# A graph layer and a mixture of experts on one core: the shared expert's products from plain float32 operands

## The chip, the cores and the metric

The kernel runs on one core of a Trainium2 chip. The metric is the device time in microseconds (us) of one execution. One number stands for one execution, and the number before is the median of three.

## What is computed

Two layers follow one another on `x` [10000, 1024] in float32. The first is an attention layer over 10000 edges. The second gives every row to two shared experts and to the two best of eight routed ones. Cut to what matters (the second layer, whose first half is the routing stage of the kernel):

```
x  = x + gnn(layernorm(x), W, a, src, dst)           # [10000, 1024]
y  = layernorm(x)
scores = softmax(y @ gate_w + gate_b)                # [10000, 8], the two largest are taken
swiglu(y, w1, b1, w2, b2, w3, b3) = (silu(y @ w1 + b1) * (y @ w2 + b2)) @ w3 + b3
shared = mean over 2 experts of swiglu(y, sw1, sb1, sw2, sb2, sw3, sb3)    # hidden width 64 each
routed = sum over the chosen 2 of 8 of weight * swiglu(y, rw1, rb1, rw2, rb2, rw3, rb3)
x  = x + shared + routed
```

## The kernel before

The rows are worked off in 79 tiles of 128. Each engine has its own instruction stream, written out by hand, and the streams meet only in semaphores. There are three stages: the edges (79 steps, up to about 1098 us of the profile), the routing stage (about 1100 to 1778 us) and the experts (to the end). The change touches the routing stage alone. Products with full accuracy are made there in float32r (a rounded float32 that TensorE takes in one go): each factor is split into a high part and a remainder, and three products, high by high, high by low and low by high, are added up.

All engines run the function `route_step(j, c)`, one call per tile, in a software pipeline: step c works on tiles c-1 to c+5. TensorE's stream in step c is:

1. `shared_up(j, c + 1, 0, UP_FIRST)`: the first 5 of 8 slices of the up product of tile c+1. One product gives both hidden halves of the two shared experts and the gate, 2 x (128 + 8) = 272 columns, into `pu`. Lines L1678 to L1680 are the three products of a slice.
2. `transpose_glu(j, c)` (L1689): the gated values `glu_t` of tile c are turned into `tg`. It waits for VectorE's `glu` of tile c.
3. `transpose_xn(j, c + 2)` (L1662): the normalized rows `xn` of tile c+2 are turned into `tp`, eight transposes.
4. `shared_up(j, c + 1, UP_FIRST, KD)`: the other three slices, and the bias (L1682).
5. in one step of four, `place_rows` (L1646 to L1653): counts the tiles' rows by class of expert pairs, in plain float32 products.
6. `shared_down(j, c)` (L1700): the down product of tile c, 1024 columns in two halves, into `dp`: three products and the bias, eight matmuls. It waits for `gT_lo`.

ScalarE's stream: `gT(c)` (rounds `tg` to `gT_hi`), `xnT(c + 2)` (rounds `tp` to `xnT_hi`, L977), the squares of tile c+3 (L960), gate and tanh of c+1, `exp_of(c + 4)` (L951), `normalize(c + 3)` (L970, writes `xn`), `relu_of(c + 4)` (L955).

VectorE's stream: `shared_out(c - 1)` (L1314, `z_t` = `dp` + `x1` - 1), `glu(c)` (L1292, L1295), `residual(c + 3)` (L1276, L1281, L1285: row sums and the minus mean), `gT(c)` (L1307, remainder `gT_lo`), `xnT(c + 2)` (L1301, remainder `xnT_lo`), `weight(c + 4)` (L1260 to L1266), and once for each group of four tiles `pick`, `classify` (begins at L1338 and waits for the store of the last group's `chosen`), `weigh` and `put_in_list`, one in each of the four steps.

GpSimd's stream: `gather_acc(c + 5)` (L669, an indirect DMA of the edge stage's sums), `power_of(c + 3)` (L711 to L716), an indirect DMA into the class lists (L739), `count`, and `order_weights` (L679 to L687) in the step c = 6 of the group. `normalize` waits for `power_of`.

SyncE's queue issues the other DMAs in program order: the store of `z_t`, the loads of `where_t` and `x_in`, `store_chosen` (it waits for `order_weights`), and the store of `xn` into `normed`.

Group steps are counted here as 0 to 3: in step 0 TensorE places rows and GpSimd counts, in step 1 VectorE writes the places, in step 2 GpSimd orders the weights.

Of the kernel before, what the change touches and what calls it, by code (L numbers as in the profile page):

```python
# [52 lines left out]
UP_FIRST = 5  # L53
LINES = 8
# [42 lines left out]
def build(nc, x, idx, keys, where0, w, a, up, gate_b, b1, b2, dn, ob, out):  # L97
# [19 lines left out]
    with whole:  # L117
# [67 lines left out]
        with tables:  # L185

            first = tile(tables, "first", [P, NE, D], f32r)
            with route:
# [6 lines left out]
                xnT_hi = tile(route, "xnT_hi", [P, 2, KD, P], f32r)  # L195
                shared_hi = tile(route, "shared_hi", [P, D], f32r)
                shared_lo = tile(route, "shared_lo", [P, D], f32r)
# [3 lines left out]
                xnT_lo = tile(route, "xnT_lo", [P, 2, KD, P], f32r)  # L201
                up_b = tile(route, "up_b", [P, 2, P + NE], f32r)
                up_b_raw = x1[0:KB, 0, 0:2 * (P + NE)].rearrange("p (w n) -> p w n", w=2)
                two_ones = tile(route, "two_ones", [P, P], f32r)
                routed_b_raw = x1[:, 0, 2 * (P + NE):2 * (P + NE) + H]
# [4 lines left out]
                gT_hi = tile(route, "gT_hi", [P, P], f32r)  # L210
                gT_lo = tile(route, "gT_lo", [P, P], f32r)
                den = tile(route, "den", [P, 3])
                x_sum = tile(route, "x_sum", [P, 1])
                minus_mean = tile(route, "minus_mean", [P, 2])
                var = tile(route, "var", [P, 2])
                r_std = tile(route, "r_std", [P, 2])
                shift = tile(route, "shift", [P, 2])
# [73 lines left out]
            xnt_done xnhi_ready xnlo_ready up_done tanh_ready glu_ready gt_done ghi_ready glo_ready down_done  # L291
# [86 lines left out]
        def _(sp):  # L378
# [100 lines left out]
            for r in (0, 32):  # L479
                sp.dma_start(up_b_raw[r:r + 1, 0, 0:P], b1[SH:G].unsqueeze(0)).then_inc(S["bias_loaded"], 16)  # L480
                sp.dma_start(up_b_raw[r:r + 1, 1, 0:P], b2[SH:G].unsqueeze(0)).then_inc(S["bias_loaded"], 16)
                sp.dma_start(up_b_raw[r:r + 1, 1, P:P + NE], gate_b.unsqueeze(0)).then_inc(S["bias_loaded"], 16)
                sp.dma_start(down_b_raw[r:r + NS, :], ob[NE:NX, :]).then_inc(S["bias_loaded"], 16)
# [13 lines left out]
            def route_step(j, c):  # L497
# [10 lines left out]
                if is_group(j, c, 6) and not at_end(j + (c - 6) // GROUP):  # L508
                    store_chosen(j + (c - 6) // GROUP)
# [363 lines left out]
        def _(act):  # L873
# [132 lines left out]
            def route_step(j, c):  # L1006
                if is_tile(j, c, TL):
                    gT(j, c)
                if is_tile(j, c + 2, TL):
                    xnT(j, c + 2)  # L1010
# [850 lines left out]
```

## Time and profile before

| | us |
|---|---|
| median of 3 executions | 2444.61 (2443.93 to 2448.34) |
| the profiled execution | 2452.9, its span 2451.2 |

| engine | busy us | share of the span |
|---|---|---|
| TensorE matmul | 2231.5 | 91% |
| VectorE | 1805.2 | 74% |
| GpSimd | 1427.5 | 58% |
| ScalarE | 1300.4 | 53% |

A timeline row gives start and duration in us, engine, line, operation, output and inputs, shapes and count; in brackets stands how long the engine was idle before it and what released it. Matmuls are pipelined, so the time that one takes of the engine is the distance from its start to the next start, not its duration.

### The profile page before, as it was taken

The page shows a single profiled execution, that of the slowest core. Times are in us where ns is not written, and L with a number is a line of the kernel's source. Part 1 is how long each engine was busy: PE and PEld are TensorE (multiplying, and loading weights), DVE is VectorE, ACT ScalarE, POOL GpSimd, SP SyncE. Part 2 cuts the span into 40 slices and gives each one's busy share as a digit, 9 for nine tenths or more (in the row PEclk, how much of TensorE's full clock was granted, in tenths as well). Part 3 has the DMA queues.
Part 4 walks back from the last instruction along what each step waited for, and adds up shares of the span by engine and source line. Part 5 has one row for each costly group of instructions (what it writes and reads, how often), then busy time and mean ns, then how long its engine had stood idle before and what let it go on. Part 6 is the DMA issues. An engine that isn't in the chain of part 4 may idle for free.

```text
span 2451.2 us, 46310 instructions
## 1 busy us (share of the span) xinstructions
PE 2231.5 (91%) x12337; PEld 1897.9 (77%) x12338; DVE 1805.2 (74%) x4960; ACT 1300.4 (53%) x1898; POOL 1427.5 (58%) x1508
## 2 busy tenths in 40 slices
PE   3999999999999999995888888887879999999997
PEld 2888888888888888875777777776668887888886
DVE  8666666666666666636888888887768888888876
ACT  3223232232232232227777777776457777777785
POOL 5555555554555545533555555554458777777785
PEclk9999999999999999997999999998889999999999
DMA  5444544555555656646788887778734688788650
GB/s 197 130 145 128 152 150 132 161 147 147 169 147 160 170 154 162 168 108 214 227 243 249 239 240 237 241 227 267 218 76 97 129 174 170 152 171 165 118 97 6
DMA packets 189493, 409.54 MB, mean 167 GB/s; under 512 B 74874, under 2 KB 92734, under 8 KB 189386
## 3 DMA queue, kind: packets, MB, share of 16 engines
q0 software_dynamic: 83248, 206.89, 35.3%
q1 hardware_dynamic: 105146, 198.00, 25.6%
q10 hardware_dynamic: 1056, 4.19, 0.7%
q14 instruction: 30, 0.25, 0.0%
q8 instruction: 13, 0.21, 0.0%
HBM read 252.97 MB, written 228.91 MB: 197 GB/s over the span
## 4 chain that ended last, share of the span: by engine, by line
PE 58%; DVE 12%; issue 11%; DMA 10%; POOL 5%; ACT 1%; DVEq 1%; POOLq 1%; SPq 0%; ACTq 0%
PE hp L1598 36%; DMA rows_t<-normed,tok_T 6%; PE agg L1616 6%; PE pu L1763 4%; DVE glu_e L1559 2%; PE tp L1752 2%; PE pu L1764 2%; DVE x L1276 2%; DMA normed<-chosen 2%; PE dp L1700 1%; DVE z_t L1314 1%; DMA where_t<-where 1%; DVE sum_t L1515 1%; POOL swap L682 1%; POOL listed L739 1%
## 5 line engine op out<-in xcount | busy, mean ns | idle before, releaser
L1598 PE MATMUL hp<-w_hi,aggT_hi 128*128 128x512 f32 x1264 | 403.6, 400 | 0.0
L1598 PE MATMUL hp<-w_lo,aggT_hi 128*128 128x512 f32 x1264 | 397.5, 396 | 0.0
L1598 PE MATMUL hp<-w_hi,aggT_lo 128*128 128x512 f32 x1264 | 397.2, 395 | 0.0
L1598 PEld LDWEIGHTS hp<-w_hi,aggT_lo 128*128 128x128 f32 x1264 | 237.4, 188 | 57.8
L1598 PEld LDWEIGHTS hp<-w_lo,aggT_hi 128*128 128x128 f32 x1264 | 237.4, 188 | 57.2
L1598 PEld LDWEIGHTS hp<-w_hi,aggT_hi 128*128 128x128 f32 x1264 | 231.9, 188 | 50.6
L852 POOL DMA_INDIRECT out<-sum_t,tok_T x105 | 167.2, 1592 | 113.6 <-DVE sum_t L1515 92.9
L902 ACT ACTIVATE x_e<-dst_rows,affine 128x1024 f32<-128x1024 f32 x79 | 98.4, 1245 | 246.4 <-DVE affine L1204 246.4
L572 POOL DMA_INDIRECT src_rows<-in_x,edge_idx x79 | 93.0, 1178 | 203.9 <-DMA src_keys<-in_keys 190.6
L599 POOL DMA_INDIRECT where<-edge_no_two,first_idx_two x79 | 81.7, 1035 | 215.8 <-DVE first_idx_two L1198 208.3
L669 POOL DMA_INDIRECT acc_t<-acc,where_t x79 | 82.3, 1041 | 211.9 <-DVE minus_mean L1285 133.4
L1678 PE MATMUL pu<-up_hl,xnT_hi 128*128 128x272 f32 x632 | 190.7, 302 | 3.5 <-DVE xnT_lo L1301 3.5
L914 ACT ACTIVATE result<-hp 128x1024 f32<-128x1024 f32 x79 | 80.9, 1024 | 197.2 <-PE hp L1598 197.2
L1680 PE MATMUL pu<-up_hl,xnT_lo 128*128 128x272 f32 x632 | 183.6, 291 | 0.0
L1679 PE MATMUL pu<-up_hl,xnT_hi 128*128 128x272 f32 x632 | 183.6, 290 | 0.0
L1515 DVE SCALAR_TENSOR_TENSOR sum_t<-tg,w_two,sum_t 128x1024 f32<-128x1024 f32 x104 | 133.4, 1283 | 67.1 <-ACT sum_t L1075 66.6
L1616 PEld LDWEIGHTS agg<-same,x_e 128*128 128x128 f32 x1264 | 156.3, 195 | 25.9 <-ACT x_e L902 10.9
L1616 PE MATMUL agg<-same,x_e 128*128 128x128 f32 x1264 | 157.3, 279 | 18.5 <-ACT x_e L902 18.5
L1190 DVE TENSOR_SCALAR of_edge<-where_e_two 128x1 f32<-128x1 int32 x79 | 12.1, 154 | 208.7 <-DMA where_e_two<-where,edge_idx 208.7
L1763 PE MATMUL pu<-up_hl,x_hi 128*128 128x512 f32 x424 | 157.9, 410 | 0.1
L1763 PE MATMUL pu<-pair_up,x_hi 128*128 128x512 f32 x416 | 151.0, 401 | 0.3 <-issue 0.3
L612 POOL DMA_INDIRECT acc<-result,add_idx_two x79 | 128.1, 1621 | 34.2 <-ACT add_idx_two L916 19.4
(247 smaller groups left out, 6336.2 us busy)
## 6 DMA issues: line engine op xcount, KB each, us to landing
acc<-result SPq DMA_DIRECT2D x79, 520.0 KB, 5.1
x_in<-in_x SPq DMA_DIRECT2D x79, 512.0 KB, 5.4
normed<-xn SPq DMA_DIRECT2D x78, 512.0 KB, 4.0
out<-z_t SPq DMA_DIRECT2D x78, 512.0 KB, 7.0
up_raw<-in_up SPq DMA_DIRECT2D x18, 287.0 KB, 5.3
src_keys<-in_keys SPq DMA_DIRECT2D x79, 64.0 KB, 3.0
w_raw<-in_w SPq DMA_DIRECT2D x8, 512.0 KB, 9.2
first<-down_d SPq DMA_DIRECT2D x1, 4096.0 KB, 18.7
```

The costliest lines, as they stand in the source:

```text
L572: pool.indirect_dma_start(out=rows[:, s, :], out_offset=None, in_=x, in_offset=bass.IndirectOffsetOnAxis(ap=edge_idx[s][:, col:col + 1], a ...
L612: pool.indirect_dma_start(out=acc, out_offset=bass.IndirectOffsetOnAxis(ap=add_idx[s][0:n, :], axis=0), in_=result[0:n, s, :], in_offset=N ...
L669: pool.indirect_dma_start(out=acc_t[:, c % 2, :], out_offset=None, in_=acc, in_offset=bass.IndirectOffsetOnAxis(ap=where_t[c % 4][:, :], a ...
L852: pool.indirect_dma_start(out=out, out_offset=bass.IndirectOffsetOnAxis(ap=tok_T[:, t:t + 1], axis=0), in_=sum_t[:, u, :], in_offset=None, ...
L902: act.activation(x_e[:, s, :], dst_rows[:, s, :], ACT.Identity, scale=affine[:, 0:1], bias=affine[:, 1:2]).then_inc(S["xe_ready"], 1)
L1515: dve.scalar_tensor_tensor(out=sum_t[:, u, :], in0=outputs_of(j, c)[1], scalar=w_two[:, c % 4, 1:2], in1=sum_t[:, u, :], op0=ALU.mult, op1 ...
L1598: mm = pe.matmul(out_ap[:, c0:c1], left, right[:, c0:c1], start=s, stop=e)
L1616: pe.matmul(agg[:, d * P:(d + 1) * P], x_e[:, s, d * P:(d + 1) * P], same[:, s, :], start=True, stop=True)
L1678: pe.matmul(to, xnT_hi[:, u, d, :], columns(d, 0), start=d == 0, stop=False)
L1679: pe.matmul(to, xnT_hi[:, u, d, :], columns(d, 1), start=False, stop=False)
L1680: pe.matmul(to, xnT_lo[:, u, d, :], columns(d, 0), start=False, stop=False)
L1763: pe.matmul(pu[:, 0, :], x_hi[:, u, d, :], own, start=d == 0, stop=False, skip_group_check=True)
```

## The change

The up and down products of the shared experts, and the gate, are made from float32 operands that aren't split. `xnT_hi` and `xnT_lo` become one float32 tile `xnT`; ScalarE's copy of `tp` is all that is needed, and VectorE's subtraction is gone. In the same way `gT_hi` and `gT_lo` become `glu_T` with two buffers. The up weights are loaded from the input into `up_sh`, without the 8 unused columns between the halves (264 columns), and the down weights with one DMA into `shared`, in place of four. The biases stay float32r products. In each step 24 float32r products of 272 columns become 8 float32 products of 264, and 6 of 512 columns become 2. `order_weights` and `store_chosen` move from step 6 to step 5 of the group. Code that only renames is left out of this diff:

```
@@ loads (SyncE), before the first routing step
+            for u in range(2):
+                sp.wait_ge(acc_loaded[u], 16)
+            for c0, c1, to in ((SH, W2, 0), (W2 + SH, UP, P)):
+                sp.dma_start(up_sh[:, :, to:to + c1 - c0], up[:, 0:KD * UP].rearrange("p (d n) -> p d n", n=UP)[:, :, c0:c1]
+                             ).then_inc(S["shared_raw"], 16)
...
                 if c == -3:
-                    for l, to in enumerate((shared_hi, shared_lo)):
-                        for i in range(NS):
-                            sp.dma_start(to[i * H:(i + 1) * H, :].bitcast(f32), down_d[NE + i, l, :, :]
-                                         ).then_inc(S["shared_loaded"], 16)
+                    sp.dma_start(shared[:, :], dn[SH:G, :]).then_inc(S["shared_loaded"], 16)
@@ SyncE and GpSimd, route_step
-                if is_group(j, c, 6) and not at_end(j + (c - 6) // GROUP):
-                    store_chosen(j + (c - 6) // GROUP)
+                if is_group(j, c, 5) and not at_end(j + (c - 5) // GROUP):
+                    store_chosen(j + (c - 5) // GROUP)
-                if is_group(j, c, 6) and not at_end(j + (c - 6) // GROUP):
-                    order_weights(j + (c - 6) // GROUP)
+                if is_group(j, c, 5) and not at_end(j + (c - 5) // GROUP):
+                    order_weights(j + (c - 5) // GROUP)
@@ ScalarE
-                act.activation(xnT_hi[:, c % 2, :, :].rearrange("p k e -> p (k e)"), tp[:, :], ACT.Copy
-                               ).then_inc(S["xnhi_ready"], 1)
+                act.activation(xnT[:, c % 2, :, :].rearrange("p k e -> p (k e)"), tp[:, :], ACT.Copy
+                               ).then_inc(S["xnT_ready"], 1)
-                act.activation(gT_hi[:, :], tg[:, HALF:HALF + P], ACT.Copy).then_inc(S["ghi_ready"], 1)
+                act.activation(glu_T[:, c % 2, :], tg[:, HALF:HALF + P], ACT.Copy).then_inc(S["ghi_ready"], 1)
@@ VectorE: the remainders
-            def xnT(j, c):
-                dve.wait_ge(S["xnhi_ready"], j * 4 + (c + 1))
-                dve.tensor_tensor(out=xnT_lo[:, c % 2, :, :].rearrange("p k e -> p (k e)"), in0=tp[:, :],
...
-            def gT(j, c):
-                dve.wait_ge(S["ghi_ready"], j * 4 + (c + 1))
-                dve.tensor_tensor(out=gT_lo[:, :], in0=tg[:, HALF:HALF + P], in1=gT_hi[:, :].bitcast(f32),
...
@@ TensorE, shared_up
-                    pe.wait_ge(S["xnlo_ready"], t + 1)
+                    pe.wait_ge(S["xnT_ready"], t + 1)
+                    if isinstance(j, int) and c == 0:
+                        pe.wait_ge(S["shared_raw"], 32)
...
-                    pe.matmul(to, xnT_hi[:, u, d, :], columns(d, 0), start=d == 0, stop=False)
-                    pe.matmul(to, xnT_hi[:, u, d, :], columns(d, 1), start=False, stop=False)
-                    pe.matmul(to, xnT_lo[:, u, d, :], columns(d, 0), start=False, stop=False)
+                    pe.matmul(to, xnT[:, u, d, :], up_sh[:, d, :], start=d == 0, stop=False)
@@ TensorE, shared_down
-                pe.wait_ge(S["glo_ready"], t + 1)
+                pe.wait_ge(S["ghi_ready"], t + 1)
...
-                for i, (left_, right) in enumerate(((gT_hi, shared_hi), (gT_hi, shared_lo), (gT_lo, shared_hi),
-                                                    (two_ones, down_b))):
+                for i, (left_, right) in enumerate(((glu_T[:, c % 2, :], shared), (two_ones[:, :], down_b))):
```

## Rows read from the trace of the kernel before

**Rows 1.** Busy time by stretch: engines, instructions (x), granted clock, DMA share, GB/s
```profile
1140.21:1692.55 552.34, 475.78 (x3083) 420.71 (x3081) 481.23 (x1339) 428.22 (x640) 301.93 (x490) 1.00 0.79 239
```

**Rows 2.** Timeline: VectorE's first and seventieth shared output (start, us, engine, line)
```profile
1140.21 1.23 DVE L1314 SCALAR_TENSOR_TENSOR z_t<-dp,x 128x1024 f32<-128x1024 f32 x1 [0.64 <-PE dp L1700]
...
1692.55 1.23 DVE L1314 SCALAR_TENSOR_TENSOR z_t<-dp,x 128x1024 f32<-128x1024 f32 x1
```

**Rows 3.** Timeline of TensorE over one routing step and the placing before it
```profile
1422.79 0.59 PE L1646 MATMUL tg<-in_class,earlier_rows 128*128 128x256 f32 x2
...
1424.89 0.62 PE L1700 MATMUL dp<-shared_lo,gT_hi 128*128 128x512 f32 x2
...
1426.28 0.29 PE L1678 MATMUL pu<-up_hl,xnT_hi 128*128 128x272 f32 x1
...
1428.05 0.29 PE L1680 MATMUL pu<-up_hl,xnT_lo 128*128 128x272 f32 x1
1428.39 0.33 PE L1689 MATMUL tg<-ident,glu_t 128*128 128x128 f32 x1
1428.59 1.06 PE L1662 MATMUL tp<-ident,xn 128*128 128x128 f32 x8
1429.41 0.37 PE L1678 MATMUL pu<-up_hl,xnT_hi 128*128 128x272 f32 x1
...
1430.62 0.29 PE L1682 MATMUL pu<-up_b,two_ones 128*128 128x272 f32 x1
1431.43 0.74 PE L1700 MATMUL dp<-shared_hi,gT_hi 128*128 128x512 f32 x2 [0.53 <-DVE gT_lo L1307]
...
1433.41 0.29 PE L1678 MATMUL pu<-up_hl,xnT_hi 128*128 128x272 f32 x1
```

**Rows 4.** Timeline of VectorE in the same step
```profile
1426.60 1.23 DVE L1314 SCALAR_TENSOR_TENSOR z_t<-dp,x 128x1024 f32<-128x1024 f32 x1 [1.07 <-PE dp L1700]
...
1431.03 0.15 DVE L1285 TENSOR_SCALAR minus_mean<-x_sum 128x1 f32<-128x1 f32 x1
1431.10 0.28 DVE L1307 TENSOR_TENSOR gT_lo<-tg,gT_hi 128x128 fp32r<-128x128 f32 x1
1431.30 1.22 DVE L1301 TENSOR_TENSOR xnT_lo<-tp,xnT_hi 128x1024 fp32r<-128x1024 f32 x1
...
1434.92 1.23 DVE L1314 SCALAR_TENSOR_TENSOR z_t<-dp,x 128x1024 f32<-128x1024 f32 x1
...
1449.80 0.17 DVE L1338 CAST chosen<-top_at 128x8 f32<-128x8 uint32 x1 [1.16 <-DMA normed<-chosen]
```

**Rows 5.** Timeline of TensorE in the edge stage: plain float32 products
```profile
611.72 1.95 PE L1616 MATMUL agg<-same,x_e 128*128 128x128 f32 x16
613.50 0.28 PE L1618 MATMUL e_sum<-of_edge,same 128*128 128x1 f32 x2
```

**Rows 6.** Timeline of all engines: from row sums to normalized rows, and weights
```profile
1439.29 0.15 DVE L1285 TENSOR_SCALAR minus_mean<-x_sum 128x1 f32<-128x1 f32 x1
...
1440.36 1.03 POOL L669 DMA_INDIRECT acc_t<-acc,where_t  x1 [3.36 <-DVE minus_mean L1285]
...
1442.62 1.24 ACT L970 ACTIVATE xn<-x,shift,r_std 128x1024 f32<-128x1024 f32 x1 [0.22 <-POOL shift L716]
...
1447.08 0.20 POOL L687 TENSOR_TENSOR chosen<-swap,chosen 128x4 f32<-128x4 f32 x1
...
1448.06 1.04 POOL L669 DMA_INDIRECT acc_t<-acc,where_t  x1 [0.78 <-issue]
```

**Rows 7.** Tile z_t in the stretch 1200 to 1700: landing of its store
```profile
DMA to landing us min/median/max: 3.3/7.3/15.3
```

**Rows 8.** Timeline, start of the stage: second gather and first shared product
```profile
1107.95 1.02 POOL L669 DMA_INDIRECT acc_t<-acc,where_t  x1 [0.30 <-issue]
...
1125.01 0.59 PE L1678 MATMUL pu<-up_hl,xnT_hi 128*128 128x272 f32 x1 [2.37 <-DVE xnT_lo L1301]
```

**Rows 9.** DMA queues of the page: packets, MB, share of 16 engines' span
```profile
q1 hardware_dynamic: 105146, 198.00, 25.6%
```

More of the change, by code:

```diff
@@ L53 @@
 UP_FIRST = 5
+UPS = 2 * P + NE
 LINES = 8
@@ L194, in build @@
                 down_b_raw = xn[0:KB, 1, :]
-                xnT_hi = tile(route, "xnT_hi", [P, 2, KD, P], f32r)
-                shared_hi = tile(route, "shared_hi", [P, D], f32r)
-                shared_lo = tile(route, "shared_lo", [P, D], f32r)
+                xnT = tile(route, "xnT", [P, 2, KD, P])
+                shared = tile(route, "shared", [P, D])
                 down_b = tile(route, "down_b", [P, D], f32r)
@@ L200, in build @@
                 x1 = tile(route, "x1", [P, 4, D])
-                xnT_lo = tile(route, "xnT_lo", [P, 2, KD, P], f32r)
-                up_b = tile(route, "up_b", [P, 2, P + NE], f32r)
-                up_b_raw = x1[0:KB, 0, 0:2 * (P + NE)].rearrange("p (w n) -> p w n", w=2)
+                up_sh = tile(route, "up_sh", [P, KD, UPS])
+                up_b = tile(route, "up_b", [P, UPS], f32r)
+                up_b_raw = x1[0:KB, 0, 0:UPS]
                 two_ones = tile(route, "two_ones", [P, P], f32r)
-                routed_b_raw = x1[:, 0, 2 * (P + NE):2 * (P + NE) + H]
+                routed_b_raw = x1[:, 0, UPS:UPS + H]
                 routed_b_hi = tile(route, "routed_b_hi", [P, H], f32r)
@@ L209, in build @@
                 glu_t = tile(route, "glu_t", [P, P])
-                gT_hi = tile(route, "gT_hi", [P, P], f32r)
-                gT_lo = tile(route, "gT_lo", [P, P], f32r)
+                glu_T = tile(route, "glu_T", [P, 2, P])
                 den = tile(route, "den", [P, 3])
                 x_sum = tile(route, "x_sum", [P, 1])
[L214 to L217, printed above, removed]
+                of_row = tile(route, "of_row", [P, 4, 2])
+                minus_mean, var, r_std, shift = (of_row[:, i, :] for i in range(4))
                 gates = tile(route, "gates", [P, GROUP, NE])
@@ L1476, in biases @@
                 dve.wait_ge(S["bias_hi"], 3)
-                dve.tensor_tensor(out=up_b[32:KB, :, :], in0=up_b_raw[32:KB, :, :],
-                                  in1=up_b[32:KB, :, :].bitcast(f32), op=ALU.subtract)
+                dve.tensor_tensor(out=up_b[32:KB, :], in0=up_b_raw[32:KB, :], in1=up_b[32:KB, :].bitcast(f32),
+                                  op=ALU.subtract)
                 dve.scalar_tensor_tensor(out=down_b[32:KB, :], in0=down_b_raw[32:KB, :], scalar=1.0 / NS,
@@ L1659, in transpose_xn @@
                 pe.wait_ge(S["xn_ready"], t + 1)
-                wait(pe, S["xnlo_ready"], t)
+                wait(pe, S["xnT_ready"], t)
                 for d in range(KD):
@@ L1687, in transpose_glu @@
                 pe.wait_ge(S["glu_ready"], t + 1)
-                wait(pe, S["glo_ready"], t)
+                wait(pe, S["ghi_ready"], t)
                 pe.transpose(tg[:, HALF:HALF + P], glu_t[:, :], ident[:, :]).then_inc(S["gt_done"], 1)
```

42 lines of the change are left out of this document (16 added, 26 removed).

## The prediction

> **What bounds the kernel now.** I read the busy table first, then the busy time by stretch. Between the first and the seventieth shared output the clock is granted in full, VectorE is busy for 481 of 552 us and TensorE for 476 [rows 1]. Two engines at 87% and 86% mean that neither share decides, so the timeline of one step comes next. The step's length is had from VectorE's shared outputs: 1692.55 - 1140.21 = 552.34 us for 69 steps, or 8.00 us each [rows 2].
>
> In TensorE's timeline [rows 3] the work of a step, without its waits, is: five slices of the up product, 14 distances in 1428.05 - 1426.28 = 1.77 us, so 0.126 each and 1.90 for 15; the two kinds of transposes 1428.39 to 1429.41 = 1.02; three slices to the bias 1.21; the bias 0.13; the down product 1431.43 to 1433.41 = 1.98. That is 6.24 us. Placing, once in four steps, lasts from 1422.79 to the second down pair at 1424.89, 2.10, less the first down pair: the last three pairs take 1426.28 - 1424.89 = 1.39, so the first of 1.98 takes 0.59, and placing 1.51, or 0.38 per step. Together 6.62 us of 8.00; the rest is waiting.
>
> VectorE's timeline of the same step [rows 4] shows for what. From one shared output to the next it works almost without a gap: the remainder of the gated values starts at 1431.10, that of x at 1431.30, the next shared output at 1434.92, 8.32 us after the last one. TensorE waits for VectorE in the down product (0.53 us before it, for gT_lo [rows 3]), and VectorE sometimes waits for TensorE (1.07 us before 1426.60) and once per group for a store (1.16 us before L1338 [rows 4]). So VectorE's stream sets the step, with a few waits on top.
>
> **The change part by part.**
>
> *VectorE.* The remainder of x goes: 1.22 us by duration [rows 4], about 1.13 of the stream since the next instruction overlaps. The remainder of the gated values takes 1431.10 to 1431.30, 0.20. So 1.33 us of 8.00 leave this stream. The weights' store leaves a step earlier, so the wait before L1338 (1.16, 0.29 per step) should go as well. VectorE then needs at most 8.00 - 1.33 = 6.67 us and is no longer the bound. ScalarE's copies stay: it was busy for 428 of 552 us [rows 1], 6.2 per step.
>
> *TensorE.* The stage before this one has plain float32 products: eight of 128 columns, shown as 16 records, in 613.50 - 611.72 = 1.78 us, 0.2225 each [rows 5]. At the full 2.4 GHz that is 534 cycles for 128 columns: four times 128 and 22 over. Four times 264 columns are 0.440 us, and with the same 22 cycles 0.449; four times 512 are 0.853, with them 0.862. Up: 8 x 0.449 = 3.59 against 24 x 0.126 = 3.03, so +0.56. Down: 2 x 0.862 = 1.72 against three pairs of 0.47 (1.41, of [rows 3]), so +0.31. TensorE's work becomes 6.24 + 0.87 = 7.11, and with placing 7.49 us per step. Bounds: the bare four passes give 7.11 - 0.09 = 7.02 and, with the 0.12 that the first down pair takes more after a wait gone too, 6.90, so 7.28 with placing. From above, the float32r products show 1.39 us for 3 x 1024 columns, 0.453 ns each: at that pace a pass over 264 columns takes 0.120 and one over 512 0.232, so 8 x 0.478 = 3.83 and 2 x 0.928 = 1.86, together +1.25, and 7.87 with placing. I take 7.49, as the float32 row is the same form of instruction.
>
> A sentence on the pages: the Trainium skill, page "TensorE: Matmul & The Clock Gate", section "Weight-path perf modes — Fast Weight Load (FWL) and DoubleRow", says that the fast load of weights is off for float32, and its section on LDWEIGHTS gives columns / 1.2 GHz for a load, 107 ns for 128. Loads like that, if they didn't overlap products, would be a rival (below). The 16 records of [rows 5] follow one another at 0.111 us with their loads among them, so here the trace doesn't show them bare.
>
> *Who else is late.* With TensorE at 7.11 us in a step without placing, three chains are next.
>
> (a) Glu. VectorE's shared output starts 1426.60 - 1426.28 = 0.32 us after TensorE's step begins, and the turned gated values follow at 1428.39, 2.11 after it [rows 3, 4]. Five new slices take 5 x 0.449 = 2.25. Covered by 0.14 us.
>
> (b) Normalized rows. The row sums are ready 1431.18 - 1426.28 = 4.90 us into the step [rows 3, 4]. From them (1439.44) to the start of `normalize` (1442.62) it takes 3.18 us, with GpSimd's gather beginning 0.92 after them, and the writing of xn takes 1.24 [rows 6]. So xn is there at 4.90 + 3.18 + 1.24 and 0.1 for the signal = 9.42, and TensorE asks for it at 7.11 + 2.25 + 0.20 (the turned gated values, 1428.39 to 1428.59 [rows 3]) = 9.56. Just covered.
>
> (c) The moved `order_weights`. Today it ends 1447.28 - 1439.44 = 7.84 us after the row sums, and the next gather starts 0.78 later [rows 6]. Moved to step 1, it stands behind the list write that first copies token numbers and waits for the places, which I put at 0.3 us more, an estimate: end at 8.14, next gather at 8.92. The next row sums come after 7.11, their gather could start at 8.03, so it is 0.89 late, and xn of that step is at 9.42 + 0.89 = 10.31, 0.75 after TensorE asks. Once in four steps: 0.19 per step. (Bounds: 0 if GpSimd catches up, 0.30 if the loads of where_t, queued behind the held store on SyncE, delay one more gather.) SyncE is held in step 1 by `store_chosen` as it is now in step 2; behind it wait the stores of xn and z_t and the loads of where_t and x_in.
>
> The step becomes 7.49 + 0.19 = 7.68 us, 0.32 less than 8.00. Over 69 steps 22.4 us.
>
> *Ends of the stage.* The load of up_sh starts when the first two gathers have landed, the second issued at 1107.95 [rows 8]. It has 2048 pieces of 512 or 544 bytes. The queue's packets took 0.256 x 2451.2 x 16 / 105146 = 0.095 us of an engine each [rows 9]: 2048 x 0.095 / 16 = 12.2 us. With a gather of 5 to 8 us it lands at 1125 to 1128. The first up product started at 1125.01 [rows 8] and could start 1.2 us earlier without the remainder. So between -1.2 and +4 us; I take +1. The last nine steps, with their own stalls, I let gain 1. The one load of `shared` for four is hidden: it is wanted only by the first down product. Sum: 22.4 us.
>
> Against the profiled execution: 2452.9 - 22.4 = 2430.5. That execution was 8.3 us above the median, so for the median 2444.6 - 22.4 = 2422 us.
>
> **The rivals.**
>
> 1. *TensorE's work alone sets the step* and GpSimd's lateness is absorbed: 7.49, so 69 x 0.51 = 35 us, 2409; with the lower bound 7.28, 2395. For it: placing gives the others 1.5 us of slack once per group. Against it: (c) falls in a step without that slack.
> 2. *Float32 passes run at the pace of float32r*, and the step is 7.87 with nothing left to wait for, or 8.00 with (c) late by half: gain 0 to 9 us, 2436 to 2445, in part no change. For it: a pass per column is slower in the float32r rows of [rows 3]; against it: [rows 5] directly.
> 3. *Slower: the store of z_t.* It is held on SyncE behind `store_chosen` until at least 8.14 us after the row sums, while z_t itself is ready at 7.11 - 4.90 + 0.32 + 1.23 = 3.76, so 4.4 late. Its buffer is wanted again two steps (15.4 us) less the 1.23 of the writing later, which leaves 9.7 us for landing. Landing took 7.3 in the middle and up to 15.3 [rows 7], while the DMA engines were busy at 0.79 [rows 1], which becomes 0.82. It costs time above 9.7, and the gain is gone where the wait is 4 x 0.32 = 1.3 us per group, so where such stores land after 11 us. At 15.3 each, 5.6 us per group, 1.4 per step: 69 x (1.4 - 0.32) = +75, 2519.
> 4. *Slower: weight loads of float32 stand bare*, 16 + 4 per step. The nearest row is eight transposes with their loads in 0.82 us [rows 3], 0.10 each: +2.05, a step of 9.54, +106 us, 2551. The rows of [rows 5] speak against it. This is the rule of the Trainium skill's page named above.
>
> That the change doesn't do what it says would show as a remainder left in VectorE's stream; with the diff I give it nothing.
>
> **How the numbers follow.** Forecast (2413 to 2432) 0.50, rival 1 (2401 to 2413) 0.20, rival 2 (2432 to 2445) 0.22, rival 3 (from 2446) 0.06, rival 4 0.02. A measurement of this kernel tells about 0.2% from no change, 4.9 us. Faster by more (below 2439.7): 0.50 + 0.20 + 0.14 of rival 2 = 0.84. Within: 0.09. Slower: 0.07. The range 2402 to 2440 leaves out the slow end of rival 2, rivals 3 and 4 and some of rival 1, together under 0.2.
>
> **What would show it.** The changed kernel's timeline should show float32 records of the shared up product 0.22 us apart, 16 in a row of eight slices, and down records 0.43 apart; VectorE without L1301 and L1307, its shared output nearly always released by TensorE; TensorE waiting for xn about 0.75 us once in four steps, and not for glu; GpSimd's gather late after `order_weights`. Distances of 0.24 and more would be rival 2. Shared outputs released by the store of z_t would be rival 3. The prediction is wrong if ScalarE or GpSimd turns out to be behind TensorE in every step and not in one of four, or if the granted clock falls below full in the stage.

## The result, and the profile after

The changed kernel takes 2454.93 us (median of 10 runs, 2448.28 to 2464.75) against 2444.64 (10 runs, 2443.79 to 2448.34) of the kernel before on the same chip: ratio 1.0041 [1.0028, 1.0054]. It is slower by 10 us, where 22 us less were predicted. Its runs also scatter by 16 us, those of before by 5.

The profiled execution has a span of 2456.3 us (before 2451.2). First the busy table of the page (busy us, share of the span, instructions), then the busy time by stretch of the routing stage: length, PE, PEld, DVE, ACT, POOL, granted clock, DMA share, GB/s.

```profile
PE 2288.1 (93%) x11547; PEld 1858.7 (76%) x11548; DVE 1697.9 (69%) x4802; ACT 1288.8 (52%) x1898; POOL 1432.4 (58%) x1508
...
1140.00:1690.00 550.00, 513.02 (x2323) 379.69 (x2322) 385.28 (x1173) 407.40 (x627) 296.71 (x479) 0.99 0.76 234
```

Beside [rows 1]: VectorE has fallen from 87% to 70% of this stretch, as the change wants it, and TensorE has risen from 86% to 93%. One might read a kernel that is now bound by TensorE at work. But records of products overlap in a busy sum, and it says nothing of how long a step is. That comes, as in [rows 2], from the shared outputs of VectorE. The first starts at 1141.40, the seventieth at 1703.23: 561.83 us for 69 steps, 8.14 each, where before had 8.00 and the prediction 7.68.

The next view is the same timeline over two groups of four tiles: the start of each shared output, and what VectorE waited for before it.

```profile
1355.92 1.22 DVE L1302 SCALAR_TENSOR_TENSOR z_t<-dp,x 128x1024 f32<-128x1024 f32 x1
...
1368.45 1.22 DVE L1302 SCALAR_TENSOR_TENSOR z_t<-dp,x 128x1024 f32<-128x1024 f32 x1 [4.44 <-PE dp L1679]
...
1400.08 1.22 DVE L1302 SCALAR_TENSOR_TENSOR z_t<-dp,x 128x1024 f32<-128x1024 f32 x1 [1.96 <-PE dp L1679]
```

The step from 1355.92 to 1368.45 is 12.53 us long. The three after it take 7.03, 7.33 and 7.56 (outputs at 1375.48, 1382.81, 1390.37), and the next fourth one 9.71. So the steps have to be told apart by their place in the group of four. Class 0 is the step that has the placing in it. The mean of each class over tiles 5 to 68, from the starts of the shared outputs:

| | class 0 (placing) | 1 | 2 | 3 | sum of four |
|---|---|---|---|---|---|
| before | 7.94 | 8.40 | 7.44 | 8.29 | 32.1 |
| predicted | 8.62 | 7.11 | 7.11 | 7.86 | 30.7 |
| after | 10.76 | 7.06 | 7.34 | 7.62 | 32.8 |

The predicted row is the prediction's own sum: 7.11 of work, in class 0 the placing (1.51), and in class 3 the lateness of (c) (0.75), since the gather behind the ordering of weights is that of step 2, and TensorE turns its rows one step later. Class 1 is met. Class 0 is 2.14 longer, class 2 0.23, and class 3 is 0.24 shorter. What is to be explained lies in the placing step.

**What the waits of the stage say.** The table of waits of after, 1140 to 1690 (engine, line, what it waited for: us in total, times, longest):

```profile
ACT xn L969 <- POOL of_row L715: 81.0, 65, 2.9
...
DVE z_t L1302 <- PE dp L1679: 49.2, 20, 4.4
...
PE tp L1646 <- ACT xn L969: 35.0, 33, 2.2
...
POOL acc_t L668 <- DMA where_t<-where: 18.9, 5, 4.0
...
PE tg L1669 <- DVE glu_t L1294: 0.7, 2, 0.5
```

In the kernel before, the same table and stretch have these two waits:

```profile
PE tg L1689 <- DVE glu_t L1295: 48.9, 50, 1.8
...
PE dp L1700 <- DVE gT_lo L1307: 26.0, 52, 0.6
```

TensorE's wait for VectorE is gone (0.7 us), as predicted. Its wait for xn has come, but with 35.0 us, 0.51 per step, where the prediction had 0.19. And xn in turn waits for GpSimd.

**The chain in one placing step.** The timeline of after from 1346 to 1362, the rows of this chain alone:

```profile
1346.15 0.21 POOL L686 TENSOR_TENSOR chosen<-swap,chosen 128x4 f32<-128x4 f32 x1
1346.65 0.41 SPq L488 DMA_DIRECT2D normed<-chosen  x1
...
1347.27 0.36 SPq L464 DMA_DIRECT2D normed<-xn  x1
1347.89 0.33 SPq L464 DMA_DIRECT2D out<-z_t  x1
...
1348.41 0.55 SPq L455 DMA_DIRECT2D where_t<-where  x1
...
1349.15 0.35 SPq L452 DMA_DIRECT2D x_in<-in_x  x1
...
1350.75 0.35 SPq L464 DMA_DIRECT2D normed<-xn  x1
1351.36 0.92 SPq L464 DMA_DIRECT2D out<-z_t  x1
...
1355.75 1.16 POOL L668 DMA_INDIRECT acc_t<-acc,where_t  x1 [3.86 <-DMA where_t<-where]
...
1357.57 1.22 DVE L1275 SCALAR_TENSOR_TENSOR x<-exp_y,x_in 128x1024 f32<-128x1024 f32 x1
...
1357.91 0.93 POOL L715 TENSOR_TENSOR of_row<-of_row 128x1 f32<-128x1 f32 x1
1358.95 1.24 ACT L969 ACTIVATE xn<-x,of_row 128x1024 f32<-128x1024 f32 x1 [2.86 <-POOL of_row L715]
...
1360.25 1.66 PE L1646 MATMUL tp<-ident,xn 128*128 128x128 f32 x8 [2.21 <-ACT xn L969]
```

Read it from the top. SyncE has been held by `store_chosen` (L488) until GpSimd had ordered the weights. In 4.7 us it then issues what had gathered behind: two pairs of 512 KB stores (xn and z_t), the load of `where_t`, and the load of `x_in`. `where_t`, which is small, is wanted by the gather one step on. It was issued at 1348.41, and the gather starts at 1355.75, 7.34 us later, released by its landing. `power_of` stands behind the gather on GpSimd, `normalize` behind that on ScalarE, and TensorE stands idle for 2.21 us.

The stretches around it (columns as above) show where the load was in the meantime, and what the idle time does:

```profile
1352.00:1356.00 4.00, 4.00 (x16) 2.72 (x15) 2.74 (x13) 3.44 (x7) 0.25 (x1) 1.00 1.02 405
1356.00:1360.00 4.00, 1.92 (x9) 1.15 (x7) 2.75 (x5) 1.14 (x2) 3.59 (x5) 1.00 1.01 287
1360.00:1364.00 4.00, 3.75 (x15) 3.24 (x15) 2.34 (x9) 3.45 (x6) 0.37 (x2) 0.58 0.79 304
```

The DMA engines are full for 8 us (share 1.02 and 1.01, 405 GB/s in the first stretch, against a mean of 234). TensorE is busy for 1.92 of 4 us, and in the next stretch its granted clock is 0.58 of full: mostly the lower level of 1.2 GHz. The eight transposes take 1.66 us at 1360.25, where they take 1.09 at full clock.

**Three kinds of placing steps.** All 16 that start between 1190 and 1690 fall into three groups: 7 take about 9.7 us, 5 about 10.84, 4 about 12.5. Without any wait such a step takes 7.03 (the plain step above) and 1.64 for the placing (its first product starts at 1364.31, the down product at 1365.95), so 8.67. The second kind has the whole idle time: 8.67 + 2.21 = 10.88. It looks like this in the timeline of after:

```profile
1414.81 0.56 SPq L455 DMA_DIRECT2D where_t<-where  x1
...
1421.68 1.03 POOL L668 DMA_INDIRECT acc_t<-acc,where_t  x1 [3.40 <-ACT exp_y L959]
...
1423.71 1.22 DVE L1275 SCALAR_TENSOR_TENSOR x<-exp_y,x_in 128x1024 f32<-128x1024 f32 x1
1423.71 1.26 POOL L715 TENSOR_TENSOR of_row<-of_row 128x1 f32<-128x1 f32 x1
1425.10 1.24 ACT L969 ACTIVATE xn<-x,of_row 128x1024 f32<-128x1024 f32 x1 [2.81 <-POOL of_row L715]
...
1426.39 1.09 PE L1646 MATMUL tp<-ident,xn 128*128 128x128 f32 x8 [2.21 <-ACT xn L969]
```

The gather is put down to exp_y, but exp_y (1419.65, 1.15 us) had ended 0.88 us earlier. It starts 6.87 after the issue of its `where_t`, so the load is the likelier releaser here too. In all 16 placing steps, whichever releaser the view names, the gather starts 0.88 to 0.90 us after the landing of its `where_t` (run e4 below bears it out). The product that makes `shift` (L715, one column) takes 1.26 us, where it takes 0.19 in most steps. Of its 62 rows from 1190 to 1700, nine are over 0.5 us, one in each placing step of the second and third kind, and none in the kernel before. Those nine start with VectorE's L1275 or after it and end 0.05 us behind it. In the seven placing steps of the first kind L715 starts before L1275, by 0.06 us or less, and keeps its 0.19. The third kind adds the fall of the clock: its mean is 12.52 us, 1.67 above the second kind's 10.84. These four steps have a mean clock of 0.86, all others 1.00. So three things are stacked: a held queue, one held instruction, a fall of the clock. The runs below take them apart.

### The profile page after: what moved, and what is told of

It reads as the page before. It is cut to its first block, busy times and chain, and to the rows that moved or that the text cites. A ratio compares the mean times of both kernels' runs of the same rounds, so it can differ in the third digit from the quotient of the medians.

```text
span 2456.3 us, 44573 instructions
## 1 busy us (share of the span) xinstructions
PE 2288.1 (93%) x11547; PEld 1858.7 (76%) x11548; DVE 1697.9 (69%) x4802; ACT 1288.8 (52%) x1898; POOL 1432.4 (58%) x1508
## 4 chain that ended last, share of the span: by engine, by line
PE 61%; DMA 12%; issue 9%; POOL 6%; DVE 6%; ACT 2%; SPq 1%; POOLq 1%; DVEq 1%; ACTq 0%
PE hp L1582 36%; PE agg L1600 6%; DMA rows_t<-normed,tok_T 6%; DMA where_t<-where 4%; PE pu L1742 4%; PE tp L1731 2%; PE pu L1743 2%; PE dp L1679 2%; PE pu L1660 2%; DVE glu_e L1543 2%; POOL listed L738 1%; PE tp L1646 1%; POOL acc_t L668 1%; ACT xn L969 1%; POOL of_row L713 1%
## 5 line engine op out<-in xcount | busy, mean ns | idle before, releaser
L1660 PE MATMUL pu<-up_sh,xnT 128*128 128x264 f32 x1264 | 314.7, 393 | 1.1 <-ACT xnT L976 1.1
L1660 PEld LDWEIGHTS pu<-up_sh,xnT 128*128 128x128 f32 x1264 | 238.8, 194 | 41.1 <-ACT xnT L976 1.5
L851 POOL DMA_INDIRECT out<-sum_t,tok_T x105 | 167.3, 1593 | 110.4 <-DVE sum_t L1499 85.6
L1679 PE MATMUL dp<-shared,glu_T 128*128 128x512 f32 x316 | 150.3, 598 | 0.4 <-ACT glu_T L989 0.4
L1646 PE MATMUL tp<-ident,xn 128*128 128x128 f32 x632 | 89.4, 287 | 64.5 <-ACT xn L969 63.5
```

Of the source, the lines that this page charges most:

```text
L851: pool.indirect_dma_start(out=out, out_offset=bass.IndirectOffsetOnAxis(ap=tok_T[:, t:t + 1], axis=0), in_=sum_t[:, u, :], in_offset=None, ...
L1646: last = pe.transpose(tp[:, d * P:(d + 1) * P], xn[:, c % 2, d * P:(d + 1) * P], ident[:, :])
L1660: pe.matmul(to, xnT[:, u, d, :], up_sh[:, d, :], start=d == 0, stop=False)
L1679: mm = pe.matmul(dp[:, h:h + HALF], left_, right[:, h:h + HALF], start=i == 0, stop=i == 1)
```

## The experiments

Ratios are to the kernel before, on the same chip, with the 95% interval. No kernel leaves out a part of the computation. The kernel before took 2442.0 us beside e1 to e4, 2451.2 beside e5 to e8 on another chip, and 2443.8 beside e9 to e11, so runs of different groups are compared by their ratios. "Classes" are the means of the table above, from the one profiled execution of each run.

**e1: the whole move undone.** The float32 products are kept, `store_chosen` and `order_weights` go back to where they were.

```
-                if is_group(j, c, 5) and ...:   store_chosen(j + (c - 5) // GROUP)
+                if is_group(j, c, 6) and ...:   store_chosen(j + (c - 6) // GROUP)
-                if is_group(j, c, 5) and ...:   order_weights(j + (c - 5) // GROUP)
+                if is_group(j, c, 6) and ...:   order_weights(j + (c - 6) // GROUP)
```

> The changed kernel with order_weights (GpSimd) and store_chosen (SyncE) back in step 6 of the group; all products stay plain float32. Theory A (the move is to blame: it holds SyncE's queue and GpSimd in step 1, so that the where_t load, the gather and with them normalize come late in the placing step, at 9.7 to 12.5 us instead of 8.7): the placing steps fall to about 9 us and the kernel to 2410 to 2430. Theory B (the chain row sums, GpSimd, normalize, relu is the bound wherever the weights stand): the long step only moves to another place, and the kernel stays at 2445 to 2460. Theory C (the float32 products themselves cost the time): no change, near 2455.

Measured: 0.9954 [0.9938, 0.9971], 2431.96 us; classes 8.47, 7.07, 7.39, 8.22. Without the move the change is faster than before, so the move is what made it slower (theory A, with the time 2 us above the range that I gave it). Class 0 is 2.29 us shorter than in after. Class 3 is 0.60 longer, for the wait that the move was to take away comes back, from the table of waits of e1:

```profile
DVE chosen L1326 <- DMA normed<-chosen: 34.1, 16, 2.4
```

**e2: the move alone**, in the kernel before (the same two calls, the other way round).

> The kernel before with only the move: order_weights and store_chosen in step 5 of the group; the products stay split float32r. Theory A in its strict form (the move costs by itself): slower than before by 5 to 20 us. Theory A with the condition that the steps are short: the split kernel's steps of 7.4 to 8.4 us hide it, and the wait of VectorE before L1338 goes (14 us in 16 waits), so 2430 to 2446. Theories B and C: the same or faster by up to 14 us.

Measured: 1.0016 [1.0002, 1.0030], 2447.44; classes 8.91, 8.42, 7.44, 7.45. The move takes 0.84 from class 3 and adds 0.97 to class 0. That is at the lower edge of theory A's strict form. One placing step is as the third kind, 11.94 us with a clock of 0.86, behind 2.21 us of idle TensorE. So the harm isn't made by the float32 products: in the kernel before it is nearly paid for by the wait it removes. In the changed kernel it isn't: there the move adds 2.29 to class 0 and takes 0.60 from class 3. That it is the missing slack of TensorE which makes the difference is argued from the shorter steps, and no run isolates it.

**e3: only the store goes back.** `order_weights` stays moved, `store_chosen` is issued one step later, when the weights are ready and SyncE needn't wait.

```
-                if is_group(j, c, 5) and ...:   store_chosen(j + (c - 5) // GROUP)
+                if is_group(j, c, 6) and ...:   store_chosen(j + (c - 6) // GROUP)
```

> The changed kernel with store_chosen alone back in step 6 of the group; order_weights stays in step 5. SyncE is then never held for the weights, GpSimd is as late as in the changed kernel. If the held queue (where_t landing late behind two stores of 512 KB) is the cause: the gather in the step before placing starts at 1.0 us after the row sums in place of 2.1, and the kernel falls to 2410 to 2430. If GpSimd's own lateness is the cause: no more than 5 us faster than the changed kernel, 2450 or above.

Measured: 0.9904 [0.9886, 0.9922], 2419.68; mean step 7.66, classes 8.94, 7.06, 7.38, 7.33. This single line is worth 35 us between the spans of the two profiled executions (2456.3 to 2421.7), 1.4% by the ratios, and it lands on the predicted time: 0.9904 x 2444.6 = 2421, with a step of 7.66 where 7.68 was forecast. The wait of SyncE's queue in the stage, first in the kernel before, then in after, then in e3:

```profile
SPq L491 <- POOL chosen L687: 116.1, 16, 7.3
```

```profile
SPq L488 <- POOL chosen L686: 119.5, 16, 7.7
```

```profile
SPq L488 <- POOL chosen L686: 4.5, 16, 0.5
```

So the queue was held just as long before. What is new is when: in step 1, ahead of the `where_t` of the gather that starts with the placing step, where before it stood ahead of the one after it. The placing step in the timeline of e3, whose shared output starts at 1345.11:

```profile
1334.04 0.37 SPq L455 DMA_DIRECT2D where_t<-where  x1
...
1343.90 1.03 POOL L668 DMA_INDIRECT acc_t<-acc,where_t  x1 [2.29 <-DVE of_row L1284]
...
1345.93 0.18 POOL L715 TENSOR_TENSOR of_row<-of_row 128x1 f32<-128x1 f32 x1
1346.23 1.24 ACT L969 ACTIVATE xn<-x,of_row 128x1024 f32<-128x1024 f32 x1 [0.65 <-POOL of_row L715]
...
1347.53 1.09 PE L1646 MATMUL tp<-ident,xn 128*128 128x128 f32 x8
```

`where_t` is issued 9.86 us before the gather (7.34 in after), the gather is released by the row sums, L715 has its 0.19 us back, and the transposes start with no wait named. From the row sums of the step before the placing step (class 3) to the gather e3 has 0.98 us, after 2.15 (longest 2.66), before 1.21.

**e4: `where_t` one step earlier**, with the store left where the change puts it. This leaves SyncE held, and takes away only that its victim is late.

```
-                if is_tile(j, c + 6, TL) and (not isinstance(j, int) or c >= -2):
-                    sp.wait_ge(S["inv_ready"], s + 3)
-                    load_where(s + 6, (c + 6) % 4)
+                if is_tile(j, c + 7, TL) and (not isinstance(j, int) or c >= -3):
+                    sp.wait_ge(S["inv_ready"], s + 4)
+                    load_where(s + 7, (c + 7) % 4)
```

> The changed kernel with each load of where_t issued one step earlier (tile c+7 in place of c+6, into the buffer whose last reader is done); nothing else. If the gather waits for where_t behind the held queue: the gather in the step before placing starts on time and the kernel falls by 15 to 40 us, to 2415 to 2440. If not, 2450 to 2460 as the changed kernel.

Measured: 0.9943 [0.9924, 0.9961], 2428.75; classes 8.92, 7.11, 7.34, 7.72. With SyncE still held the gather follows the row sums after 0.98 us, as in e3, no clock falls, and the placing steps have the same mean, though they scatter from 8.47 to 9.98 us where those of e3 lie between 8.82 and 8.95. So it is the late `where_t` by which the held queue makes the gather of the placing step late, not the stores of xn or z_t. It isn't the whole harm. e4's ratio is 0.4% above e3's, and its profiled execution was its fastest (2419.94), so that its classes show it too well. Class 3 stays at 7.72 (e3: 7.33). The tables of waits name one thing that is left, VectorE's wait for the landing of the gather, first in e4, then in e3:

```profile
DVE den L1259 <- DMA acc_t<-acc,where_t: 46.2, 33, 3.0
```

```profile
DVE den L1259 <- DMA acc_t<-acc,where_t: 2.0, 2, 1.6
```

A gather lands 6.8 us after its issue in the median of e4's stage, 4.9 in e3's. That the transfers let go at once make it late is likely; no run takes it alone.

**e5: both.**

> The changed kernel with store_chosen back in step 6 and each load of where_t issued one step earlier. Theory A1 (the one cause is the held SyncE queue, and either cure removes all of it): the same as with store_chosen back alone, 2415 to 2424, step 7.6 to 7.7 us. Theory A2 (where_t late costs on its own, too): 5 to 10 us faster than that, 2408 to 2416.

Measured: 0.9908 [0.9893, 0.9924], 2427.61; classes 8.93, 7.06, 7.38, 7.33, the same as e3 in each, and the ratios agree within their intervals. Both edits remove one cause, and once SyncE isn't held an earlier `where_t` gives nothing (the two ratios come from different chips).

**e7: `where_t` earlier in the kernel before**, to see whether that is a gain that was open anyway.

> The kernel before with each load of where_t issued one step earlier, nothing else. Its steps are set by VectorE and its late gather in one of four steps is hidden: within 3 us of the kernel before.

Measured: 1.0001 [0.9987, 1.0015], 2451.13. It isn't. The late `where_t` is a cost of the changed order, not an old one.

**e9: the `shift` product moved to ScalarE**, in after, the store still holding the queue. Of the three small instructions of `power_of`, GpSimd keeps two.

```
-                order.done(pool.tensor_tensor(out=r_std[:, u], ..., op=ALU.pow))
-                order.wait()
-                pool.tensor_tensor(out=shift[:, u], in0=minus_mean[:, u], in1=r_std[:, u], op=ALU.mult
+                pool.tensor_tensor(out=r_std[:, u], ..., op=ALU.pow
...
+                        act.activation(shift[:, u:u + 1], minus_mean[:, u:u + 1], ACT.Identity, scale=r_std[:, u:u + 1]
+                                       ).then_inc(S["shift_ready"], 1)
+                        act.wait_ge(S["shift_ready"], j * 4 + (c + 1))
```

> The changed kernel with the last small product of power_of (shift = minus mean times 1/std, L715 on GpSimd) done on ScalarE instead, just ahead of normalize; the weights stay in step 5. In the changed kernel's trace 9 of 16 placing steps are 10.8 or 12.5 us and not 9.7, and in those nine this product takes 0.7 to 1.3 us in place of 0.19, beside VectorE's L1275; in four of them TensorE's clock falls. Theory P (GpSimd is held while VectorE reads two SBUF operands, and that lengthens the wait past the point where the clock falls): the placing steps are all near 9.7 to 10, none with a lower clock, and the kernel is 10 to 18 us faster than the changed one, 2437 to 2446 where before is 2444.6. Theory Q (the long product is only a symptom; the gather is as late): placing steps of three kinds as before, within 4 us of the changed kernel.

Measured: 0.9941 [0.9924, 0.9958], 2429.05; classes 9.86, 7.05, 7.44, 7.06. The gain is larger than I had expected, 1.0% by the ratios, in part since class 3 falls as well, from 7.62 to 7.06. All 16 placing steps now take 9.62 to 10.15 us: the kinds of 10.84 and 12.5 are gone, and the clock is 1.00 in each. One such step in the timeline of e9 (its line numbers are one higher):

```profile
1348.03 1.03 POOL L668 DMA_INDIRECT acc_t<-acc,where_t  x1 [5.40 <-DMA where_t<-where]
...
1350.41 1.24 ACT L970 ACTIVATE xn<-x,of_row 128x1024 f32<-128x1024 f32 x1
...
1351.70 1.09 PE L1647 MATMUL tp<-ident,xn 128*128 128x128 f32 x8 [1.14 <-ACT xn L970]
```

The gather still waits for `where_t` (2.08 us behind the row sums of class 3, as in after), but from the gather's start to the transposes it takes 3.67 us here and 4.71 in the second kind of after (1426.39 - 1421.68). TensorE idles for 1.14 and not 2.21 (0.8 to 1.5 in the 16 steps), and its clock falls in none of them. That divides the cost of the placing step. The held instruction and the fall of the clock behind it make up the distance from after to e9, 10.76 - 9.86 = 0.90 us. The late `where_t` alone is about the distance from e9 to e3, 9.86 - 8.94 = 0.92. By after's own seven steps of the first kind (9.70 us, no instruction held) the two parts are 1.06 and 0.76. The 0.56 us of class 3 belong to neither: there no L715 was long, and the edit only shortens GpSimd's chain.

**e8: `power_of` ahead of the gather on GpSimd**, in e5. If the gather delays the normalized rows, putting it second should help.

```
-                if is_tile(j, c + 5, TL) and (not isinstance(j, int) or c >= -3):
-                    gather_acc(j, c + 5)
                 ... power_of ...
+                if is_tile(j, c + 5, TL) and (not isinstance(j, int) or c >= -3):
+                    gather_acc(j, c + 5)
```

> The changed kernel with store_chosen back in step 6, where_t one step earlier, and on GpSimd power_of ahead of gather_acc in each step. normalize then starts about 0.7 us sooner after the row sums (2.5 in place of 3.2), the gather about 2 us later. If the chain through power_of is what TensorE still waits for in the placing step: 5 to 15 us faster than the version without it. If the gather's landing (about 6 us) then is late for the next step: slower by 10 us and more, with VectorE waiting at L1259 for acc_t.

Measured: 0.9990 [0.9975, 1.0006], 2446.24, some 19 us worse than e5. GpSimd now waits for the squares ahead of the gather, and the gathers land late. Its table of waits has

```profile
DVE den L1259 <- DMA acc_t<-acc,where_t: 81.6, 46, 3.8
```

where e5, the run before this edit, has 3.6 us in 3. The gather must go first; its own late start is what has to be cured.

**e6: only the up product in float32**, in e3. The down product is split into float32r parts again, with VectorE's remainder of the gated values.

```
-                for i, (left_, right) in enumerate(((glu_T[:, c % 2, :], shared), (two_ones[:, :], down_b))):
+                for i, (left_, right) in enumerate(((gT_hi, shared_hi), (gT_hi, shared_lo), (gT_lo, shared_hi),
+                                                    (two_ones, down_b))):
...
+            def gT(j, c):
+                dve.wait_ge(S["ghi_ready"], j * 4 + (c + 1))
+                dve.tensor_tensor(out=gT_lo[:, :], in0=tg[:, HALF:HALF + P], in1=gT_hi[:, :].bitcast(f32), ...)
```

> The changed kernel with store_chosen back in step 6, and with the down product of the shared experts in float32r again (split gated values and weights, VectorE's remainder gT_lo back); up product and gate stay plain float32. If TensorE's work sets the plain steps: it loses 0.3 us of work per step, so 69 x 0.3 = 20 us less, 2400. If the chain row sums, GpSimd, normalize, relu is as long as TensorE's work (6.9 to 7.0 us): nearly nothing, 2412 to 2422. If gT_lo behind the residual is late for the down product: slower than with store_chosen back, above 2424.

Measured: 0.9910 [0.9892, 0.9927], 2427.37; classes 8.35, 7.36, 7.22, 7.43, a step of 7.57. The ratio is that of e3 within the intervals. The down product in float32 neither gives nor costs beyond the intervals: placing steps are longer with it (8.94 against 8.35), others shorter (7.06 against 7.36 in class 1). e6's 69 steps take 5.9 us less than e3's and its last nine 2.6 more. The gain of the change lies in the up product, and I put it down to the remainder of x (1.22 us of VectorE).

**e10: `order_weights` ahead of the list write**, in e3. What is left of (c): in step 1 the ordering of weights stands behind the write of the list.

```
+                if is_group(j, c, 5) and not at_end(j + (c - 5) // GROUP):
+                    order_weights(j + (c - 5) // GROUP)
                 ... copy of the token numbers, list write ...
-                if is_group(j, c, 5) and not at_end(j + (c - 5) // GROUP):
-                    order_weights(j + (c - 5) // GROUP)
```

> The changed kernel with store_chosen back in step 6, and order_weights still in step 5 but ahead of that step's token copy and list write on GpSimd, so that it runs while VectorE works out the places. With store_chosen back the gather of the next step starts 1.56 us after the row sums, late by 0.6; that should become 1.0 to 1.2 and the step before and at placing shorter by 0.3 to 0.4: 16 to 17 groups, 4 to 8 us faster, ratio to before 0.987 to 0.989. If it isn't GpSimd's lateness that leaves the placing step at 8.94 us (8.54 by TensorE's work): ratio 0.990 to 0.992.

Measured: 0.9876 [0.9858, 0.9895], 2415.82, the lowest ratio of all, though its interval still touches e3's; a step of 7.58, classes 8.88, 7.06, 7.39, 7.05. Class 3 goes from 7.33 to 7.05: the gather of class 2, the first behind the ordering of weights, follows its row sums after 1.13 us, in e3 after 1.56. The waits of TensorE for xn in the stage, by line (xcount, busy us, mean ns, idle us before it and what ended it), in e3 and then in e10:

```profile
L1646 PE MATMUL tp<-ident,xn 128*128 128x128 f32 x568 | 77.5, 280 | 14.1 <-ACT xn L969 11.0
```

```profile
L1646 PE MATMUL tp<-ident,xn 128*128 128x128 f32 x568 | 77.4, 280 | 7.4 <-ACT xn L969 4.8
```

Each falls as its cause is taken: 35.0 us in after, 20.2 in e9, 11.0 in e3, 4.8 in e10.

**e11: e10 with the `shift` product on ScalarE as well.**

> The version before this one in the list, and the shift on ScalarE as well. The chain from row sums to normalize loses about 0.2 us on GpSimd and gains 0.2 to 0.3 on ScalarE in each step: within 5 us of the version without it if that chain isn't the bound of the plain steps; slower by 5 to 15 us if it is.

Measured: 0.9894 [0.9876, 0.9912], 2418.12; classes 8.86, 7.05, 7.44, 7.13. No further gain. With the gather in time the one-column product isn't held by L1275 (all of them take 0.18 or 0.19 us in e3, at most 0.22 in e10), so there is nothing left for e9's edit to repair. It was a repair of a consequence.

## Why the prediction was wrong, point by point

The step that failed is (c), the price of the moved pair `order_weights` and `store_chosen`. The prediction had it at 0.19 us per step, at most 0.30. It costs 0.56: 8.14 in after against 7.58 in e10, where the weights are ordered in time and the store doesn't hold SyncE. The parts, one by one:

- *VectorE's stream* was right. It loses the two remainders, its share in the stage falls from 87 to 70%, and TensorE's waits for it are gone (0.7 us in place of 48.9 before the gated values are turned, nothing in place of 26.0 at the down product).
- *The price of the float32 products* was right, and with it went rival 2 and rival 4. The timeline of after has a plain step (one without placing):

```profile
1406.60 2.39 PE L1660 MATMUL pu<-up_sh,xnT 128*128 128x264 f32 x10
...
1408.90 0.33 PE L1669 MATMUL tg<-ident,glu_t 128*128 128x128 f32 x1
...
1409.30 1.09 PE L1646 MATMUL tp<-ident,xn 128*128 128x128 f32 x8
1410.23 1.50 PE L1660 MATMUL pu<-up_sh,xnT 128*128 128x264 f32 x6
...
1411.37 0.48 PE L1662 MATMUL pu<-up_b,two_ones 128*128 128x264 f32 x1
...
1411.69 1.88 PE L1679 MATMUL dp<-shared,glu_T 128*128 128x512 f32 x4
...
1413.87 2.39 PE L1660 MATMUL pu<-up_sh,xnT 128*128 128x264 f32 x10
```

  The five slices and their follower take 1408.90 - 1406.60 = 2.30 (predicted 2.25), from the bias's successor, the down product, to the next step 1413.87 - 1411.69 = 2.18 (predicted 1.72 and a bias pair of 0.47, 2.19). The sixteen records of the up product leave no gap for their weight loads. Class 1 is 7.06 against 7.11. Placing was sized too low, 1.51 for 1.64: I took 0.59 us off for a down pair behind a wait, where the others take 0.47.
- *(a), glu,* was right: covered.
- *(b), normalized rows,* was right for class 1: they were just covered, which also means that any delay on GpSimd shows in full. I had written this margin down (0.14 us) and didn't draw the consequence. It was wrong for class 2, where they weren't. The step above is one of class 2, and its transposes begin 0.40 us after the turned gated values (1408.90 to 1409.30), against 0.11 in class 1 (in e3 1355.96 to 1356.07). Class 2 takes 7.34 to 7.44 us in all runs with both float32 products (e8 apart), and the sum had no term for what is over 7.11.
- *(c), the moved `order_weights`,* failed in its bounds. It was sized at 0.75 us once in four steps, with 0.30 per step as the upper end "if the loads of where_t, queued behind the held store on SyncE, delay one more gather". The named case is what happened, and the end was too low: it leaves 0.44 us per group of four for the late `where_t`, and class 0 is 2.14 over its forecast, 0.13 of it by placing. TensorE waits up to 2.21 us in the placing step, and the chain behind it adds two costs which the sum didn't have. A gather that is late by 1.2 us puts the one-column L715 behind VectorE's L1275 in 9 of 16 placing steps (0.19 becomes up to 1.26), and after the longer idle time TensorE's clock falls in 4 of them (1.67 us each). What there is of (c) itself, without the queue, is e3 against e10: 7.66 to 7.58 per step, less than half of the 0.19 I took. It lies where the prediction had it, in class 3, which e10 shortens by 0.28 us; 0.75 was forecast.
- *The held SyncE.* I wrote that it "is held in step 1 by `store_chosen` as it is now in step 2", and followed only the store of z_t behind it (rival 3). The order of the queue was right; I priced the wrong one of the four things behind it. The store of z_t has two steps of slack, and no wait of the stage names it. `where_t` has one step, and when SyncE is let go it stands behind stores of 512 KB which all start at once. The rival on the slower side was thus the right place with the wrong victim: it asked who waits for the biggest transfer, and should have asked which transfer has the least slack.
- *Ends of the stage* came out as I took them, in part by luck: the first shared output is 1.19 us later (I took 1), and from the seventieth to the last of 79 it takes 84.0 where before took 85.1 (I took 1 less). In the other runs with the same loads the first one starts between 1139.15 and 1144.58, and in those with both float32 products the last nine steps take 79.8 to 85.6.
- *The forecast without the queue.* 7.68 us per step and 2422 us are what e3 shows (7.66; 2421 by its ratio). That the sum of four is 30.7 in both is partly luck. The terms of TensorE's and VectorE's work hold, but the prediction had 8.62, 7.11, 7.11, 7.86, and e3 has 8.94, 7.06, 7.38, 7.33: classes 0 and 2 are 0.59 us longer together, and class 3 is 0.53 shorter. The account of the stage: 69 x (8.14 - 7.68) = 32 us, and e3 gives 33 back.
- *The sign on record.* The prediction was to be wrong if the granted clock fell below full in the stage. It did, in four placing steps.

What stays open. Class 3 of e4 keeps 0.39 us that freeing SyncE removes; VectorE's wait for the gather's landing is named there, and why the landing is late wasn't tested. L715 was seen to be long only where it lies with L1275, and moving it off GpSimd took the cost away, but no run doubled or shifted L1275 alone. And why the clock falls in four of the placing steps and not in the five others that idle for as long isn't told by these runs.

## What to carry to other kernels

When a waiting DMA issue is moved, list everything that the same queue issues behind it, and for each the slack until its reader: the small load with one step of slack is hurt, not the large store with two. A queue that is let go sends its backlog at once, and a small load in it lands later than alone (`where_t` after 6.0 us in the median in after, after 4.9 in e3). And when a bound has just moved to an engine with 0.14 us of cover on each side, price a lateness there in full, with what it can set off (e3 and e10: placing the store and the weights where they are ready turned +0.4% into -1.2%).

## What the runs showed of the hardware

- **A product in plain float32** of 264 columns took two records of about 0.225 us, one of 512 columns two of about 0.43, weight loads included, at full clock (worked out from the rows of the plain step above).
- **GpSimd's one-column product beside VectorE.** L715 took 0.19 us in most steps and 0.72 to 1.26 in nine where VectorE's L1275, whose two inputs (exp_y and x_in) are both in SBUF, had started with it or before it; both ended within 0.1 us. In seven more L715 started first, and took 0.19. The Trainium skill, page "SBUF — State Buffer", section "SBUF: two separate sides", says that the two engines share one pair of ports as a lock held for the whole instruction, also where VectorE has two inputs in SBUF and GpSimd's operation reads SBUF. The durations, and that the order of the starts decides, agree with that; no run here shows the lock itself.
- **A burst of transfers.** With SyncE's backlog the DMA engines stood at 1.02 and 1.01 for 8 us, at 405 and 287 GB/s. The `where_t` issued in it (1348.41) landed after 6.5 us, and its gather started 0.89 later. Over the stage the median landing of `where_t` was 6.0 us in after and 4.9 in e3.
- **The clock.** In after TensorE idled for 2.0 to 2.2 us in nine placing steps. In four of them the granted clock then fell to the lower of its two levels, 1.2 and 2.4 GHz (0.58 of full over 1360 to 1364), and cost 1.67 us each. In the 16 placing steps of e9, with 0.8 to 1.5 us of idle time, it never fell. These four in sixteen steps, not always the same number of them, are a likely reason for the 16 us by which the runs of after scatter; that was not measured.
